# A graph network layer: the last sixteen full groups fetch some rows and columns without GpSimd

### What does this kernel compute?

```python
h = relu(layernorm(x))                       # 12500 x 64
msg = mlp1(concat([h[src], edge_attr]))      # 200000 edges: three 64-wide layers with relu, layer norm, one more product
agg = segment_sum(msg, dst)                  # add the messages up at their target nodes
out = x + h + mlp2(concat([h, agg, u]))      # 12500 x 64
```

### Which lines change?

The pattern of the loop is carried on for one more turn, in groups 179 to 194. SyncE fetches one tile's rows in groups 184 and 192, ScalarE and VectorE copy two tiles as columns for groups 189 and 194, and GpSimd leaves out these six gathers. The lists of source numbers are longer by one turn; the entries that are added are read with six transfers of 128 entries each, two for the rows and four for the columns. The core of the diff:

```diff
+    SPANS = LOOPS + 1
...
-    for m in range(TURNS):
+    for m in range(2 * SPANS):
         HANDED[OWN + m * SLOTS] = (TILES - 1,)
-    for m in range(LOOPS):
+    for m in range(SPANS):
         for g in COLG:
             HANDED[g + m * LOOP] = (TILES - 2, TILES - 1)
...
+        def one_tile(g, t):
+
+            e0 = g * GROUP + (CPG - 1) * CHUNK
+            return src[e0:e0 + CHUNK].rearrange("(o m e) -> o m e", o=1, m=1)[:, :, t:CHUNK:2]
...
-                sp.dma_start(own_src, tile_sources(OWN, 1, SLOTS)).then_inc(s_ownix, 16)
+                sp.dma_start(own_src[:, 0:TURNS, :], tile_sources(OWN, 1, SLOTS)).then_inc(s_ownix, 16)
+                for m in range(TURNS, 2 * SPANS):
+                    sp.dma_start(own_src[:, m:m + 1, :], one_tile(OWN + m * SLOTS, 1)).then_inc(s_ownix, 16)
                 for y, (c, t) in enumerate(LISTS):
-                    sp.dma_start(col_src[y], tile_sources(COLG[c], t, LOOP)).then_inc(s_colix, 16)
-            sp.wait_ge(s_ownix, 16)
+                    sp.dma_start(col_src[y][:, 0:LOOPS, :], tile_sources(COLG[c], t, LOOP)).then_inc(s_colix, 16)
+                    sp.dma_start(col_src[y][:, LOOPS:SPANS, :], one_tile(COLG[c] + LOOPS * LOOP, t)).then_inc(s_colix, 16)
+            sp.wait_ge(s_ownix, 16 * (1 + 2 * SPANS - TURNS))
...
+            def own_part(m, k, q):
+
+                sp.reg_load(own_regs, own_src[0:1, bass.ds(m, 1), q * EACH:(q + 1) * EACH])
+                own_rows = [sp.snap(r, min_val=0, max_val=N - 1) for r in own_regs]
+                for e in range(EACH):
+                    p = q * EACH + e
+                    sp.dma_start(own[p:p + 1, k, 1, :], h_tab[bass.ds(own_rows[e], 1), :]).then_inc(s_own[k], 16)
...
                 load_attr(g, g % 2)
+                m, q = divmod(g - (OWN - 7), SLOTS)
+                if m < 2 * SPANS:
+                    if q == 0:
+                        sp.wait_ge(s_tra, OWN + m * SLOTS - LOOP + 1)
+                    own_part(m, m % 2, q)
...
-            act.wait_ge(s_colix, 16 * len(LISTS))
+            act.wait_ge(s_colix, 32 * len(LISTS))
...
-                edge_iter(i, i % 2, i < GROUPS, True, None, i < GROUPS - 1, early=early_at(i))
+                r = i - I2
+                edge_iter(i, i % 2, i < GROUPS, True, None, i < GROUPS - 1, columns_of(ACT_COLS, LOOPS, r), I1 + r in COLG,
+                          early_at(i))
...
-            dve.wait_ge(s_colix, 16 * len(LISTS))
+            dve.wait_ge(s_colix, 32 * len(LISTS))
...
-                edge_iter(i, i % 2, False, i <= GROUPS, 2, None, early=early_at(i))
+                edge_iter(i, i % 2, False, i <= GROUPS, 2, None, columns_of(DVE_COLS, LOOPS, i - I2), early_at(i))
...
             def single(i):
                 opens = i < GROUPS
+                r = i - I2
                 edge_iter(i, i % 2, i % SLOTS, None if i < RAWS or not opens else landed(i), opens, 0 < i <= GROUPS, i > 1,
                           attrs_count(i + 1) if i + 1 < GROUPS else None, i - I0 if I0 <= i < I0 + NBE else None,
-                          early=early_at(i))
+                          ((r // SLOTS, SPANS * 16 * P) if r in (5, 5 + SLOTS) else None) if i >= I2 else None,
+                          (COLG.index(I1 + r), SPANS if I1 + r == COLG[1] else None) if i >= I2 and I1 + r in COLG else None,
+                          early_at(i))
```

More of the change, by code:

```diff
@@ L142, in gnn_layer @@
         hn = sb("hn", [P, NBE * HALF, H])
-        assert TURNS * P <= NBE * HALF * H
+        assert 2 * SPANS * P <= NBE * HALF * H
         def source_row(r, c=0):
-            return hn[r:r + 1, :, :].rearrange("o a d -> o (a d)")[:, c * LOOPS * P:(c * LOOPS + (TURNS if r == 32 else LOOPS)) * P].bitcast(
+            return hn[r:r + 1, :, :].rearrange("o a d -> o (a d)")[:, c * SPANS * P:(c * SPANS + (2 * SPANS if r == 32 else SPANS)) * P].bitcast(
                 i32).rearrange("o (m p) -> o m p", p=P)
@@ L444, in turn @@
                             sp.wait_ge(s_tra, n * LOOP + (first - LOOP + 1))
[L445 to L449, removed]
+                        own_part(n * 2 + k, k, q)
             LATER = 14
```

### What does the profiler show before the change?

How to read it: one execution, slowest core, us unless ns; L and a number is a source line. 1 busy time by engine, 2 the same in 40 slices (tenths; PEclk the granted TensorE clock), 3 DMA queues, 4 the chain that set the end, 5 groups by cost and what they waited for, 6 DMA issues and landing times.

```text
span 1956.7 us, 47361 instructions
## 1 busy us (share of the span) xinstructions
PE 1449.6 (74%) x7534; PEld 815.1 (42%) x7534; DVE 1396.7 (71%) x8054; ACT 1089.3 (56%) x4813; POOL 1443.4 (74%) x1530
## 2 busy tenths in 40 slices
PE   1578888568777778778778777777777877777775
PEld 1244555334433334444444444434444444444443
DVE  7567777478777777777777776777776776776564
ACT  5235554257666666657656666656656656653331
POOL 7777777777777777777777777777777777777760
PEclk6689999789999999989899999999999999998997
DMA  6622222622222222222222222222222222222210
GB/s 187 141 49 58 59 59 53 44 55 61 56 55 61 55 55 61 56 61 60 55 61 60 55 61 57 56 64 55 55 60 55 55 65 61 55 60 54 59 42 14
DMA packets 178395, 119.60 MB, mean 61 GB/s; under 512 B 41182, under 2 KB 152151, under 8 KB 178071
## 3 DMA queue, kind: packets, MB, share of 16 engines
q0 software_dynamic: 48320, 49.53, 14.5%
q1 hardware_dynamic: 129607, 66.48, 12.9%
q10 hardware_dynamic: 144, 0.63, 0.1%
HBM read 106.69 MB, written 6.40 MB: 58 GB/s over the span
## 4 chain that ended last, share of the span: by engine, by line
POOL 49%; issue 20%; SPq 11%; PE 10%; ACT 4%; DVE 3%; DMA 2%; POOLq 0%; DVEq 0%
POOL hrow L541 48%; SPq L449 7%; PE agg L1201 2%; SPq L445 2%; PE l L1137 2%; PE l L1183 1%; ACT node_in L661 1%; PE l L1193 1%; SPq L427 1%; DMA arow<-in_edge_attr_dram 1%; ACT h L666 1%; PE agg L1210 1%; SPq L375 1%; ACT h L625 1%; PE tb L1127 1%
## 5 line engine op out<-in xcount | busy, mean ns | idle before, releaser
L541 POOL DMA_INDIRECT hrow<-h_tab,src_tab x1452 | 1379.8, 950 | 442.6 <-issue 441.7
L916 DVE TENSOR_SCALAR onehot<-iota,dst_tab,rstd 128x64 f32<-128x64 f32 x1564 | 375.1, 336 | 0.7 <-issue 0.7
L652 ACT ACTIVATE h<-l,w 128x512 f32<-128x512 f32 x196 | 134.5, 686 | 404.0 <-PE l L1193 367.0
L618 ACT ACTIVATE xcol<-node_in 64x1 f32 x3456 | 346.2, 185 | 6.8
L1137 PE MATMUL l<-h,w 128*128 128x512 f32 x392 | 222.0, 648 | 159.5 <-ACT h L666 159.5
L1168 PE MATMUL ta<-ident,hrow 128*128 128x128 f32 x746 | 129.3, 298 | 181.2 <-DMA hrow<-h_tab,src_tab 148.5
L894 DVE RECIPROCAL st<-st 128x8 f32<-128x8 f32 (+1 forms) x198 | 40.3, 204 | 280.7 <-ACT st L334 279.1
L1201 PE MATMUL agg<-onehot,cen 128*64 128x64 f32 x3128 | 227.0, 227 | 9.5 <-DVE onehot L916 9.5
L1183 PE MATMUL l<-xT,w 128*128 128x512 f32 x392 | 230.0, 673 | 0.0
L1217 PE MATMUL l<-h,w 128*128 128x512 f32 x392 | 221.8, 648 | 0.3 <-ACT h L652 0.3
L1168 PEld LDWEIGHTS ta<-ident,hrow 128*128 128x128 f32 x746 | 92.0, 149 | 306.7 <-DMA hrow<-h_tab,src_tab 219.1
(11 more groups left out here) (188 smaller groups left out, 1712.8 us busy)
## 6 DMA issues: line engine op xcount, KB each, us to landing
arow<-in_edge_attr_dram SPq DMA_DIRECT2D x195, 256.0 KB
own<-h_tab SPq DMA_DIRECT2D x2304, 0.2 KB
hrow<-h_tab,src_tab POOLq DMA_INDIRECT x1452
node_in<-zeros SPq DMA_DIRECT2D x1, 3328.0 KB, 24.6
xn<-in_x_dram SPq DMA_DIRECT2D x3, 1024.0 KB, 11.0
h_tab<-hn SPq DMA_DIRECT2D x3, 1024.0 KB
out_dram<-natf SPq DMA_DIRECT2D x10, 256.0 KB
nat<-in_src_dram SPq DMA_DIRECT2D x1, 768.0 KB
```

The lines of the kernel that those rows point to most:

```text
L541: pool.indirect_dma_start(out=to, out_offset=None, in_=table, in_offset=bass.IndirectOffsetOnAxis(ap=indices(j)[0:n, :], axis=0)).then_inc ...
L618: act.activation(xcol[LISTS[y][1] * H:(LISTS[y][1] + 1) * H, x, p:p + 1], node_in[H:P, bass.ds(col_rows[p - p0], 1)], ACT.Copy)
L916: last = nc.vector.tensor_scalar(onehot[:, j, q, :], iota[:, :], dst_tab[:, bass.ds(i * CPG - CPG + q // 2, 1), q % 2:q % 2 + 1], rstd[:, ...
```

### What were the times without the change?

| | |
|---|---|
| median of 3 runs | 1961.7 us (1960.68 to 1961.89) |
| the profiled execution, its own time | 1958.49 us |
| span of its profile | 1956.7 us |
| granted TensorE clock, mean | 0.932 of full speed |
| TensorE busy | 1449.6 us (74%) |
| GpSimd busy | 1443.4 us (74%) |
| VectorE busy | 1396.7 us (71%) |
| ScalarE busy | 1089.3 us (56%) |
| gathers of GpSimd (line 541) | 1452 with `hrow` as target, 1379.8 us busy |

### What was predicted before the run?

The prediction took GpSimd's gathers, one every 1.25 us, to bound the kernel where the change acts. It summed 1961.7 - 7.5 (six gathers fewer) + 1.7 (last groups trailing) = 1955.9 us, range 1953.5 to 1959.0 us.

### Faster or slower?

New time over old: 0.9967, so close to no change.

The changed kernel takes 1953.99 us (median of 8 runs, 1952.34 to 1957.02) and the kernel before 1960.7 us (median of 8). The ratio is 0.9967, with a 95% interval of 0.9958 to 0.9976: 6.7 us less, or 4.7 to 8.2 us by the interval.

The account below looks back on a forecast made before the run.

Parts of the forecast that it names:

- The gathers, 6 x 1.25 = 7.5 us: Groups 184, 189, 192 and 194: six gathers fewer on GpSimd, which never waits, end its last gather 7.5 us earlier.
- The moved work is hidden: Groups 177 to 194: fetches and copies keep up, at about 9.2 us a group against GpSimd's 9.5 us.
- The six small list transfers, 1 us each: Near 340 us: they lengthen a stop; GpSimd gathers on into eight buffers, and 0.3 us a group or more is recovered.
- The last groups trail by 1.7 us more: At the end: group 194's gathers take 7.5 us, the other engines up to 9.2 us, so 1.7 us is lost.
- The way to a slower kernel: Near 340 us: 8.2 us per small list adds 49 us, holds GpSimd about 12 us; about 1966 us; chance of slower 0.04.

Follow-up runs that it names:

- the filled kernel: The changed kernel with two more 128 x 512 products on TensorE ahead of the transposes of each of groups 186 to 193: 1953.0 us, ratio 0.9962 to the kernel before.

### Why was the prediction right, and where it was wrong?

The forecast was 1955.9 us, 5.8 us less than the 1961.7 us known then; measured were 1953.99 us beside 1960.7 us, 6.7 us less, within the range of 1953.5 to 1959.0 us. The main cause is the one that was named: **GpSimd's gathers set the pace to the end, one every 1.25 us without a stop, and there are six fewer.** With the six gathers left out and nothing put in their place the kernel took 1954.33 us, as with the whole change; with all the added work and no gather left out it took 1961.82 us, 1.0001 of before; with twelve gathers left out and nothing in their place 1943.1 us, 0.9911 of before.

- **The gathers, 6 x 1.25 = 7.5 us: right.** In the profiled pair the last gather ends only 5.6 us earlier, but 1.44 us of the difference were lost before group 179, by single gathers that took longer. From a gather just ahead of group 179 to the last one it is 7.05 us less (173.38 to 166.33), and 7.55 us (173.38 to 165.83) with the six gathers left out and nothing in their place. Twelve fewer gave 14.6 us.
- **The moved work is hidden: right, as far as the times can tell.** Sixteen row fetches a group on SyncE and 32 to 40 column copies a group on ScalarE and VectorE, with all gathers kept, changed the time by 0.0%, within 0.1% or 2 us; and the changed kernel, 1953.99 us, is no slower than the kernel with the same gathers left out and nothing in their place, 1954.33 us. The gathers kept their 0.94 us while SyncE issued fetches (sixteen of them in the 6.4 us from 1846.4 us on, for instance). The Trainium skill (DMA: Bandwidth & Descriptors, section "SWDGE vs HWDGE vs iDMA") says that DMAs issued by GpSimd get their descriptors from software on GpSimd, and those issued by SyncE from hardware. The trace agrees in so far as a gather holds GpSimd for 0.94 us and a row fetch does not.
- **The six small list transfers, 1 us each, lengthen the stop near 340 us and this is made up later: the estimate failed.** The six took SyncE 0.6 to 7.1 us each, up to seven times the estimate and far out of proportion to their 128 entries. But the full column lists fell from 3.6 to 8.2 us to 0.8 us each, the load behind the lists from 5.25 to 0.40 us, and the row fetches began 0.16 us later than before. From the first list to the first row fetches it was 31.3 us before and 30.2 us after, and the stop of TensorE was 38.7 us in both; it did not grow, and there was nothing to make up.
- **The last groups trail by 1.7 us more, since group 194 has six gathers, 7.5 us, and the others need up to 9.2 us: this step failed.** To trail means here that the last store is issued later after the end of the last gather. It was 49.9 - 46.5 = 3.4 us later in the profiled pair, about double. That a group takes longer than 7.5 us was right, but the 9.2 us were read from the pace of SyncE inside the loop, and neither SyncE nor the copies set it here: with nothing in place of the six gathers the last store was 3.8 us later. TensorE waited 3.2 us for the gathers of group 193, opened the group at the low clock and ran it at 0.71 of full speed in the mean, in 9.9 us. With the two gathers of group 194 given back, so that eight gathers or 10 us follow, such a group (0.72, 10.0 us) was hidden: 47.3 us from the last gather to the last store. With two more matrix products of TensorE ahead of its wait the clock stayed at 1.00, the group took 7.5 us, and the last store came 47.3 us after the last gather, 0.8 us more than before. The Trainium skill says of the clock (TensorE: Matmul & The Clock Gate, Part 1): "the default state is throttled, and activity releases the throttle". The trace agrees in these two, 0.71 after the wait and 1.00 where the wait was filled; but the kernel before opened group 193 at the full clock after a wait of 2.73 us.
- **What of the trailing is not shown.** Each kernel has one trace, and the times do not tell the filled kernel, 1953.0 us, from the changed one, 1953.99 us. Two kernels with all their gathers had the clock fall in group 194, to 0.71 and 0.70, and trailed as much, by 49.7 us each: one with the added work alone, one with the products ahead of the waits. Whether the change makes the last groups trail more on the average of its executions therefore stays open.
- **Why the sum came out near all the same.** The medians have 6.7 us, 0.8 us less than the 7.5 us of the gathers and about half of the 1.7 us that was forecast to be lost. The interval, 4.7 to 8.2 us, holds the 7.5 us and the forecast of 5.8 us alike, so it is not shown that anything was lost, and how the 0.8 us is made up is open. With the six gathers left out and nothing in their place it was 6.7 us too (1961.06 to 1954.33 us), so no cost of the moved work shows in it. The 1.7 us had a wrong source and did no harm because it was small: that is luck.
- **The way to a slower kernel, list transfers of 8.2 us each that fill the eight buffers: it did not come.** Small transfers took up to 7.1 us, but not in addition: the full ones and the load behind them took less, the stop stayed as long as it was, and GpSimd never stood for longer than 0.3 us between gathers.

### What carries over to other kernels?

If one queue runs through without a stop, count its instructions: each that was left out here was worth about its spacing, 1.25 us, and work moved to engines that wait cost nothing measurable here, within 2 us. The last groups are the exception, as nothing behind them hides a late one; read there how long a group takes at the low and at the full clock of TensorE. A pace read from one stage is not the limit of another: ask first which engine set it there.

### What did the runs show of the hardware?

- Groups 193 and 194 took 9.6 to 10.1 us on TensorE at a granted clock near 0.71, and 6.9 to 7.7 us at 1.00 where gathers hardly held them up. Those of the two groups that opened at the low clock (1.11 or 1.12 us for their four transposes, against 0.66 us) had waited 2.45 to 3.85 us for gathers. Such a wait is neither enough nor needed: the kernel before waited 2.73 us for group 193, ran its transposes in 0.66 us and fell within the group, to 0.83 in the mean; with twelve gathers left out, group 190 took 1.06 us for its transposes after a wait of 1.11 us. Two products of 1.9 us in all ahead of each wait went with a clock of 1.00 up to the opening of group 193, in both kernels that had them.
- The time that SyncE spent on issuing a transfer told nothing of the transfer itself: lists of 128 entries took 4.0 to 7.1 us between lists of 1152 entries that took 0.8 us. Only the whole run of transfers could be compared, from the first list to the first row fetches 337.2 to 368.5 us before and 338.5 to 368.7 us after, with 768 entries more.
